# A transformer layer on one core: its steps re-planned, and one score bank moved from the max scores to the exp scores

## The chip, the core and the metric

The kernel runs on one core of a Trainium2 chip, in one launch. The metric is the device time in microseconds, the lower the better. Before the change the median of three runs is 1118.78 us (1116.26 to 1119.11).

## The reference

Inputs are x (16 batches x 512 rows x 128 columns, float32) and the weights. Three blocks follow one another, each with a residual:

```
x = x + 0.5 * ffn(layernorm(x))
x = x + attention(layernorm(x))
x = x + 0.5 * ffn(layernorm(x))

ffn(z)       = (silu(z @ wg.T) * (z @ wu.T)) @ wd.T      hidden size 384, weights are int32 / 127
attention(z) : qkv = z @ qkv_w.T + qkv_b; 16 heads of 8 columns; rotary on q and k
               softmax(q k.T / sqrt(8)) v, then @ proj_w.T + proj_b
```

The softmax has 16 batches x 16 heads x 512 x 512 scores, which is where most of the work lies.

## The kernel before

The program is written out by hand for each engine, with semaphores between them. Each engine runs its own instructions strictly in the order of one common list, `PLAN`, and skips what is not its own.

A batch has 64 score tiles (4 groups of 4 heads, 4 row tiles, 4 heads in a group), each 128x512. Each tile is computed twice by TensorE (PE). The max copy (L708) goes to a `max_ps` bank and VectorE (DVE) reduces it to a negated row maximum (L559). When half of a batch has its maxima, they are transposed (`maxT`, L714), copied by ScalarE (ACT, L510) and placed by DMA as a row of the q operand (`rows`, L387). The exp copy (L696) then comes out with the maximum subtracted, and ACT takes its exponential into `probs` (L488). `pv` (L724) multiplies four probs tiles, from two steps, with v; its column of ones gives the denominators. The operands of a tile occupy one of four strips of 32 rows of the PE array, and the max tile beside an exp tile lies in another strip, since it runs 42 tiles (`LEAD`) ahead: two exps and two maxes can run side by side.

The unit of the plan is a step: exp, max, exp, max, and then the other work of that step. A batch has 32 steps, and pv comes in every second one. `WHEN` lists the rest of a batch's work with its step, counted from the batch's first exp; a value with .5 is put between the two tiles of the next step. So the first feed-forward network (`gate1`, `up1`, `silu1`, `hid1`, `down1`, `ffn1`), qkv and rope of a batch run while earlier batches are in their attention, and the second one (`gate2` to `ffn2`) while the next batch is. `SECOND` delays some work of batch 1. The steps below zero of batches 0 and 1 form a start without exps, and the steps behind the last exp form a tail. `WARM` puts extra matmuls in a few places of start and tail.

PSUM has 8 banks: 3 `max_ps`, 2 `exp_ps`, 1 `pv_ps`, 2 `dense_ps`. Before PE writes a score bank it waits until the bank's last tile has been read:

```
wait(pe, exp_done, n - N_EXP + 1)      # L695
wait(pe, max_done, m - N_MAX + 1)      # L707
```

All other PE work goes to the two dense banks in strict turn: `number_uses` counts the uses, and a use's bank is its number modulo 2 (L252); L688 waits for the bank's last reader. Readers are ACT for transposes, qkv and for the tanh of a gate, DVE for silu (which frees the gate's bank, L595), hid (which frees that of up, L602), ffn1, ffn2, attnAdd and oDiv. GpSimd (POOL) does the normalization, splits, rope and v from copies in SBUF. SyncE (SP) issues the loads, the placing of q and k (`place`), the rows and the store.

Of the kernel before, what the change touches and what calls it, by code (L numbers as in the profile page):

```python
# [13 lines left out]
P = 128  # L14
# [18 lines left out]
N_MAX = 3  # L33
N_EXP = 2
# [6 lines left out]
    ("load", 0, -118), ("stats1", 0, -115), ("stats1", 1, -114), ("aggr1", 0, -113), ("norm1", 0, -105),  # L41
    ("xT1", 0, -87), ("split1", 0, -87),
    ("gate1", 0, -69), ("up1", 0, -69), ("silu1", 0, -68.5), ("hid1", 0, -68),
    ("gate1", 1, -67), ("up1", 1, -67), ("silu1", 1, -66.5), ("hid1", 1, -66),
    ("gate1", 2, -66), ("up1", 2, -65), ("silu1", 2, -65), ("hid1", 2, -64.5),
    ("down1", 0, -63), ("down1", 1, -63), ("ffn1", 0, -62.5), ("down1", 2, -61), ("down1", 3, -61), ("ffn1", 1, -60.5),
    ("stats2", 0, -61), ("stats2", 1, -60), ("aggr2", 0, -59.5), ("norm2", 0, -59), ("res", 0, -58),
    ("xT2", 0, -54), ("qkv", 0, -53), ("qkv", 1, -53), ("qkv", 2, -51), ("qkv", 3, -49),
    ("rope", 0, -47), ("rope", 1, -46), ("rope", 2, -45), ("rope", 3, -43),
    ("kT", 0, -40), ("kSplit", 0, -40), ("qT", 0, -38), ("qSplit", 0, -38),  # L50
    ("place", 0, -32), ("vAug", 0, -31), ("place", 1, -28), ("place", 2, -23), ("place", 3, -16),
    ("neg", 0, -6), ("maxT", 0, -4), ("rows", 0, -4),
    ("neg", 1, 10), ("maxT", 1, 12), ("rows", 1, 12),
    ("oCopy", 0, 16), ("oT", 0, 22), ("oDiv", 0, 22.5),
    ("oCopy", 1, 32), ("oT", 1, 34), ("oDiv", 1, 34.5),
    ("attnT", 0, 37), ("proj", 0, 39), ("attnAdd", 0, 39.5),
    ("stats3", 0, 40), ("stats3", 1, 40.5), ("aggr3", 0, 41), ("norm3", 0, 41),
    ("xT3", 0, 45), ("split3", 0, 45),
    ("gate2", 0, 49), ("up2", 0, 49), ("silu2", 0, 49.5), ("hid2", 0, 50),
    ("gate2", 1, 51), ("up2", 1, 51), ("silu2", 1, 51.5), ("hid2", 1, 52),  # L60
    ("gate2", 2, 52), ("up2", 2, 53), ("silu2", 2, 53), ("hid2", 2, 53.5),
    ("down2", 0, 55), ("down2", 1, 55), ("ffn2", 0, 55.5), ("down2", 2, 57), ("down2", 3, 57), ("ffn2", 1, 57.5), ("store", 0, 58),
# [4 lines left out]
SECOND = {"xT2": 9, "qkv": 9, "rope": 9, "kT": 9, "kSplit": 9, "qT": 9, "qSplit": 9, "vAug": 9, "place": 5}  # L67
# [6 lines left out]
def plan():  # L74

    at = {}
    for b in range(B):
        for what, x, when in WHEN:
            late = SECOND.get(what, 0) if b == 1 else 0
            at.setdefault(STEPS * b + when + late, []).append((what, b, x))  # L80
    for steps in at.values():
        steps.sort(key=lambda st: (st[0] != "pv", st[0] in ("oCopy", "oT", "oDiv")))
# [10 lines left out]
    return out  # L93


PLAN = plan()


WARM = {("gate1", 0, 0): 2, ("xT2", 0, 0): 6, ("kT", 0, 0): 5, ("xT3", B - 1, 0): 6, ("gate2", B - 1, 0): 2}
# [4 lines left out]

def number_uses():


    use, done, gate, stat = {}, {}, {}, {}
    for st in PLAN:
        what, b, x = st  # L110
        if what in DENSE_USERS and not (what.startswith("down") and x % 2):
            use[st] = len(use)
# [9 lines left out]
def macaron_layer(nc, x, qkv_w, qkv_b, proj_w, proj_b, w_gate, w_up, w_down, rope_cos, rope_sin, out):  # L122
    USE, DONE, GATE, STAT = number_uses()
    GATES = list(GATE)
    with ExitStack() as ctx:
# [33 lines left out]
        x_attn = sb("x_attn", [P, T, C])  # L159
# [13 lines left out]
        hid = sb("hid", [P, J, L])  # L173
# [77 lines left out]
        def bank(st):  # L251
            return USE[st] % N_DENSE  # L252

        def wait_read(eng, st):

            eng.wait_ge(dense_read[bank(st)], USE[st] // N_DENSE + 1)
# [23 lines left out]
        def normalize(eng, ns, st):  # L280
# [3 lines left out]
            src = (x_in[b % 2], x_ffn1, x_attn)[n]  # L284
# [247 lines left out]
        def _(dve):  # L532
# [15 lines left out]
            def run(st):  # L548
# [48 lines left out]
                elif what.startswith("hid"):  # L597
# [4 lines left out]
                    nc.vector.tensor_tensor(hid[:, x, :], silu[n % 2][:], dense_ps[k][:],  # L602
                                            ALU.mult).then_inc(dense_read[k], 1)
                elif what.startswith("stats"):
                    n = int(what[-1]) - 1
                    src = (x_in[b % 2], x_ffn1, x_attn)[n]
# [25 lines left out]
                elif what == "attnAdd":  # L632
# [3 lines left out]
                    if b >= 1:  # L636
                        wait_read(dve, ("down2", b - 1, 0))
                        wait_read(dve, ("down2", b - 1, 2))
# [167 lines left out]
```

## Time and profile before

| | us |
|---|---|
| median of three runs | 1118.78 |
| the profiled execution | 1118.75 |
| its span, first to last instruction | 1116.8 |
| PE busy | 1035.4 |
| DVE busy | 896.2 |
| ACT busy | 712.9 |
| POOL busy | 528.2 |

The table gives the time that an engine had at least one instruction under way. Ends of matmuls are modelled, so the figure for PE says more than what it issues. PE's weight loads (PEld) are listed apart, and their waits show where PE's queue stood still.

### The profile page before, as it was taken

To read this page: it belongs to the slowest core of one execution; us is meant where nothing else is said; L and a number is where in the kernel's file an instruction comes from. 1 tells how busy PE (TensorE), PEld (TensorE's weight loads), DVE (VectorE), ACT (ScalarE), POOL (GpSimd) and SP (SyncE) were. 2 spreads that over 40 slices of the span, in tenths; PEclk is the share of its full clock that TensorE was granted. 3 is DMA by queue.
4 is the path that set the end of the run, shared out by engine and by line. 5 is a ranking of instruction groups with operands and counts; after the bars stand their busy time and mean duration, and the time that the engine had idled before them with its cause. 6 is when DMAs were issued, how large, how long until landed. Compare 5 with 4: busy or idle time off the path is not lost. (4 is left out here: it accounts for less than half of the span.)

```text
span 1116.8 us, 18629 instructions
## 1 busy us (share of the span) xinstructions
PE 1035.4 (93%) x6415; PEld 492.8 (44%) x6415; DVE 896.2 (80%) x1869; ACT 712.9 (64%) x1351; POOL 528.2 (47%) x574
## 2 busy tenths in 40 slices
PE   7778989999999999999999999999999999898896
PEld 5434334444444444444444444444444454333334
DVE  4567879888888889888988888898988888888413
ACT  2102767667676767677676767676676767676651
POOL 6444555647381845547282836456372716320200
PEclk9866999999999999999999999999999999999988
DMA  2110202020211102020201112020202011110000
GB/s 65 36 43 1 60 19 58 17 55 17 56 26 46 37 26 57 11 55 26 56 17 52 30 33 49 11 57 25 56 16 56 17 41 32 29 43 11 3 10 9
DMA packets 27325, 38.14 MB, mean 34 GB/s; under 512 B 8096, under 2 KB 9760, under 8 KB 27232
## 3 DMA queue, kind: packets, MB, share of 16 engines
q1 hardware_dynamic: 26656, 36.17, 12.5%
q8 instruction: 51, 0.84, 0.3%
q10 hardware_dynamic: 576, 0.79, 0.3%
q14 instruction: 42, 0.34, 0.1%
HBM read 5.34 MB, written 4.19 MB: 9 GB/s over the span
## 5 line engine op out<-in xcount | busy, mean ns | idle before, releaser
L559 DVE TENSOR_REDUCE neg_max<-max_ps 128x1 f32<-128x512 f32 x1024 | 668.6, 683 | 131.5 <-PE max_ps L708 128.5
L488 ACT ACTIVATE probs<-exp_ps 128x512 f32<-128x512 f32 x1024 | 556.3, 597 | 194.2 <-PE exp_ps L696 193.2
L708 PE MATMUL max_ps<-k_op,q_op 32*128 32x512 f32 x1024 | 326.2, 504 | 10.0 <-DVE neg_max L559 9.0
L696 PE MATMUL exp_ps<-q_op,k_op 32*128 32x512 f32 x1024 | 318.4, 497 | 17.4 <-ACT probs L488 16.3
L724 PE MATMUL pv_ps<-probs,v_aug 128*32 128x512 f32 x2048 | 274.5, 608 | 1.2 <-ACT probs L488 1.2
L696 PEld LDWEIGHTS exp_ps<-q_op,k_op 32*128 32x128 f32 x1024 | 127.1, 182 | 257.0 <-ACT probs L488 181.3
L435 POOL TENSOR_SCALAR var_eps<-mean_var 128x4 f32<-128x4 f32 x48 | 11.8, 245 | 288.4 <-DVE mean_var L623 288.4
L708 PEld LDWEIGHTS max_ps<-k_op,q_op 32*128 32x128 f32 x1024 | 129.6, 184 | 29.4 <-DVE neg_max L559 24.4
L754 PE MATMUL dense_ps<-w_downT,hid 128*128 128x128 f32 x768 | 102.5, 285 | 6.1 <-DVE hid L602 4.5
L754 PEld LDWEIGHTS dense_ps<-w_downT,hid 128*128 128x128 f32 x768 | 91.6, 194 | 21.6 <-issue 15.9
L527 ACT ACTIVATE tanh<-dense_ps 128x512 f32<-128x512 f32 x96 | 57.7, 601 | 63.6 <-PE dense_ps L747 61.6
L461 POOL TENSOR_TENSOR v_aug<-qkv,b_qkv 128x128 f32<-128x128 f32 x64 | 27.9, 467 | 140.0 <-PE pv_ps L724 140.0
L595 DVE SCALAR_TENSOR_TENSOR silu<-tanh,dense_ps 128x512 f32<-128x512 f32 x96 | 65.1, 678 | 24.1 <-ACT tanh L527 24.1
L724 PEld LDWEIGHTS pv_ps<-probs,v_aug 128*32 128x32 f32 x2048 | 40.4, 108 | 63.9 <-issue 58.4
L602 DVE TENSOR_TENSOR hid<-silu,dense_ps 128x512 f32<-128x512 f32 x96 | 65.1, 678 | 1.3
L761 PE MATMUL dense_ps<-w_qkvT,xT 128*128 128x384 f32 x128 | 57.3, 556 | 5.4 <-ACT xT L497 5.4
L437 POOL TENSOR_TENSOR rstd<-var_eps,minus_half 128x4 f32<-128x4 f32 x48 | 49.8, 1038 | 4.0
L290 POOL TENSOR_SCALAR x_hat<-x_in,mean_var,rstd 128x128 f32<-128x128 f32 x60 | 49.5, 839 | 0.6 <-issue 0.6
L290 POOL TENSOR_SCALAR x_hat<-x_ffn,mean_var,rstd 128x128 f32<-128x128 f32 x60 | 47.1, 800 | 3.0 <-issue 3.0
L290 POOL TENSOR_SCALAR x_hat<-x_attn,mean_var,rstd 128x128 f32<-128x128 f32 x60 | 47.1, 799 | 3.0 <-issue 2.8
L330 POOL TENSOR_TENSOR rot_b<-qkv,sin_t 128x512 f32<-128x512 f32 x30 | 44.9, 1521 | 0.0
L319 POOL TENSOR_TENSOR qkv<-qkv,b_qkv 128x1024 f32<-128x1024 f32 x15 | 35.8, 2389 | 14.6 <-ACT qkv L506 14.6
(120 smaller groups left out, 1133.7 us busy)
## 6 DMA issues: line engine op xcount, KB each, us to landing
q_op<-q_hi SPq DMA_DIRECT2D x128, 64.0 KB
k_op<-k_hi SPq DMA_DIRECT2D x120, 64.0 KB
x_in<-L_attn_x SPq DMA_DIRECT2D x16, 256.0 KB, 2.7
q_op<-q_lo SPq DMA_DIRECT2D x64, 64.0 KB
out<-y_out SPq DMA_DIRECT2D x16, 256.0 KB, 2.0
k_op<-k_lo SPq DMA_DIRECT2D x60, 64.0 KB
q_op<-zeros SPq DMA_DIRECT2D x64, 16.0 KB
q_op<-max_rows SPq DMA_DIRECT2D x64, 16.0 KB
```

The source lines that it names most:

```text
L290: ins = ns.tensor_scalar(x_hat[n][:, t, :], src[:, t, :], mean_var[n][:, t, 0:1], rstd[n][:, t:t + 1], ALU.subtract, ALU.mult)
L437: nc.gpsimd.tensor_tensor(rstd[n][:], var_eps[n][:], minus_half[:], ALU.pow).then_inc(rstd_ready[n], 1)
L488: nc.scalar.activation(probs[:, t, hs, :], exp_ps[n % N_EXP][:], ACT.Exp).then_inc(exp_done, 1)
L527: nc.scalar.activation(tanh[:, x, :], dense_ps[bank(st)][:], ACT.Tanh, scale=0.5).then_inc(tanh_ready, 1)
L559: nc.vector.tensor_reduce(neg_max[x // PAIR_TILES][:, t, 4 * half + hs:4 * half + hs + 1], max_ps[m % N_MAX][:], AX_X, ALU.max, negate=Tru ...
L595: nc.vector.scalar_tensor_tensor(silu[n % 2][:], tanh[:, x, :], 1.0, dense_ps[k][:], ALU.add, ALU.mult).then_inc(dense_read[k], 1)
L602: nc.vector.tensor_tensor(hid[:, x, :], silu[n % 2][:], dense_ps[k][:], ALU.mult).then_inc(dense_read[k], 1)
L696: nc.tensor.matmul(exp_ps[n % N_EXP][:], operand["k"][b % 2][head_strip(hs), g, tile(t)], operand["q"][b % 2][head_strip(hs), g, :], start ...
L708: nc.tensor.matmul(max_ps[m % N_MAX][:], operand["q"][b % 2][head_strip(hs), g, tile(t)], operand["k"][b % 2][head_strip(hs), g, :], start ...
L724: ins = nc.tensor.matmul(pv_ps[head_strip(hs), :], v_aug[b % 2][:, t, g, hs, :], probs[:, t, hs, :], start=(x % 8 == 0), stop=(x % 8 == 7))
L754: ins = nc.tensor.matmul(dense_ps[k][:, tile(x)], hid[:, j, tile(x)], w_downT[:, j, :], start=(j == 0), stop=(j == J - 1))
L761: nc.tensor.matmul(dense_ps[k][:, 0:3 * C], xT_2[:, tile(x)], w_qkvT[:], start=True, stop=True).then_inc(dense_ready, 1)
```

## The change

- `N_MAX` goes from 3 to 2 and `N_EXP` from 2 to 3.
- `WHEN` and `SECOND` get other steps. In a batch, `gate2` to `hid2` run from step 53 to 58 (before 49 to 53.5), `down2` in steps 71 and 75 (before 55 and 57), that is two batches behind in the sequence; `gate1` 0 to 2 at -70, -67 and -63 (before -69, -67 and -66); kT and qT at -34 and -33 (before -40 and -38); `oT` 0 at 18 (before 22).
- The dense banks are no longer taken in turn: each use takes the bank whose last reader, by the plan's steps plus 1 or 1.3, ends first.
- `x_attn` gets two buffers, and `hid` one for each network.
- The five warming entries lose that before kT of batch 0.

```diff
-N_MAX = 3
-N_EXP = 2
+N_MAX = 2
+N_EXP = 3
...
-    ("gate1", 0, -69), ("up1", 0, -69), ("silu1", 0, -68.5), ("hid1", 0, -68),
+    ("gate1", 0, -70), ("up1", 0, -69), ("silu1", 0, -69), ("hid1", 0, -68.5),
     ("gate1", 1, -67), ("up1", 1, -67), ("silu1", 1, -66.5), ("hid1", 1, -66),
-    ("gate1", 2, -66), ("up1", 2, -65), ("silu1", 2, -65), ("hid1", 2, -64.5),
-    ("down1", 0, -63), ("down1", 1, -63), ("ffn1", 0, -62.5), ("down1", 2, -61), ("down1", 3, -61), ("ffn1", 1, -60.5),
-    ("stats2", 0, -61), ("stats2", 1, -60), ("aggr2", 0, -59.5), ("norm2", 0, -59), ("res", 0, -58),
-    ("xT2", 0, -54), ("qkv", 0, -53), ("qkv", 1, -53), ("qkv", 2, -51), ("qkv", 3, -49),
-    ("rope", 0, -47), ("rope", 1, -46), ("rope", 2, -45), ("rope", 3, -43),
-    ("kT", 0, -40), ("kSplit", 0, -40), ("qT", 0, -38), ("qSplit", 0, -38),
-    ("place", 0, -32), ("vAug", 0, -31), ("place", 1, -28), ("place", 2, -23), ("place", 3, -16),
+    ("gate1", 2, -63), ("up1", 2, -63), ("silu1", 2, -62.5), ("hid1", 2, -62),
+    ("down1", 0, -61), ("down1", 1, -61), ("ffn1", 0, -60.5), ("down1", 2, -59), ("down1", 3, -59), ("ffn1", 1, -58.5),
+    ("stats2", 0, -60), ("stats2", 1, -58), ("aggr2", 0, -57.5), ("norm2", 0, -57), ("res", 0, -56),
+    ("xT2", 0, -51), ("qkv", 0, -49), ("qkv", 1, -49), ("qkv", 2, -47), ("qkv", 3, -45),
+    ("rope", 0, -43), ("rope", 1, -42), ("rope", 2, -41), ("rope", 3, -40),
+    ("kT", 0, -34), ("kSplit", 0, -34), ("qT", 0, -33), ("qSplit", 0, -33),
+    ("place", 0, -30), ("vAug", 0, -28), ("place", 1, -27), ("place", 2, -22), ("place", 3, -15),
...
-    ("oCopy", 0, 16), ("oT", 0, 22), ("oDiv", 0, 22.5),
+    ("oCopy", 0, 16), ("oT", 0, 18), ("oDiv", 0, 18.5),
     ("oCopy", 1, 32), ("oT", 1, 34), ("oDiv", 1, 34.5),
-    ("attnT", 0, 37), ("proj", 0, 39), ("attnAdd", 0, 39.5),
-    ("stats3", 0, 40), ("stats3", 1, 40.5), ("aggr3", 0, 41), ("norm3", 0, 41),
-    ("xT3", 0, 45), ("split3", 0, 45),
-    ("gate2", 0, 49), ("up2", 0, 49), ("silu2", 0, 49.5), ("hid2", 0, 50),
...
+    ("attnT", 0, 38), ("proj", 0, 41), ("attnAdd", 0, 41.5),
+    ("stats3", 0, 42.5), ("stats3", 1, 43), ("aggr3", 0, 44), ("norm3", 0, 44),
+    ("xT3", 0, 49), ("split3", 0, 49),
+    ("gate2", 0, 53), ("up2", 0, 53), ("silu2", 0, 53.5), ("hid2", 0, 54),
+    ("gate2", 1, 55), ("up2", 1, 55), ("silu2", 1, 55.5), ("hid2", 1, 56),
+    ("gate2", 2, 57), ("up2", 2, 57), ("silu2", 2, 57.5), ("hid2", 2, 58),
+    ("down2", 0, 71), ("down2", 1, 71), ("ffn2", 0, 71.5), ("down2", 2, 75), ("down2", 3, 75), ("ffn2", 1, 75.5), ("store", 0, 76),
...
-SECOND = {"xT2": 9, "qkv": 9, "rope": 9, "kT": 9, "kSplit": 9, "qT": 9, "qSplit": 9, "vAug": 9, "place": 5}
+SECOND = {"xT2": 5, "qkv": 5, "rope": 5, "kT": 5, "kSplit": 5, "qT": 5, "qSplit": 5, "vAug": 5, "place": 4}
...
-WARM = {("gate1", 0, 0): 2, ("xT2", 0, 0): 6, ("kT", 0, 0): 5, ("xT3", B - 1, 0): 6, ("gate2", B - 1, 0): 2}
+WARM = {("gate1", 0, 0): 2, ("xT2", 0, 0): 6, ("xT3", B - 1, 0): 6, ("gate2", B - 1, 0): 2}
...
+def reader(st):
+
+    what, b, x = st
+    if what[:-1] in ("gate", "up"):
+        return ({"gate": "silu", "up": "hid"}[what[:-1]] + what[-1], b, x), 1.3
+    if what.startswith("down"):
+        return ("ffn" + what[-1], b, x // 2), 1.3
+    if what in ("oT", "proj"):
+        return ({"oT": "oDiv", "proj": "attnAdd"}[what], b, x), 1.3
+    return st, 1.0
...
-            use[st] = len(use)
+            k = free.index(min(free))
+            last, later = reader(st)
+            free[k] = TIME[last] + later
+            use[st] = k, uses[k]
+            uses[k] += 1
...
-        x_attn = sb("x_attn", [P, T, C])
+        x_attn = [sb(f"x_attn{k}", [P, T, C]) for k in range(2)]
...
-        hid = sb("hid", [P, J, L])
+        hid = {n: sb(f"hid{n}", [P, J, L]) for n in "12"}
```

## Rows read from the trace of the kernel before

**Rows 1.** The page: span, busy us (share) xcount; groups: busy, mean ns | idle before.
```profile
span 1116.8 us, 18629 instructions
...
PE 1035.4 (93%) x6415; PEld 492.8 (44%) x6415; DVE 896.2 (80%) x1869; ACT 712.9 (64%) x1351; POOL 528.2 (47%) x574
...
L559 DVE TENSOR_REDUCE neg_max<-max_ps 128x1 f32<-128x512 f32 x1024 | 668.6, 683 | 131.5 <-PE max_ps L708 128.5
...
L595 DVE SCALAR_TENSOR_TENSOR silu<-tanh,dense_ps 128x512 f32<-128x512 f32 x96 | 65.1, 678 | 24.1 <-ACT tanh L527 24.1
```

**Rows 2.** Windows: stretch, its us, busy PE, PEld, DVE, ACT, POOL, PEclk, DMA share, GB/s.
```profile
570.00:632.24 62.24, 60.40 (x398) 28.59 (x396) 54.47 (x116) 44.20 (x86) 33.79 (x37) 1.00 0.14 37
...
62.00:104.00 42.00, 31.07 (x68) 14.09 (x69) 28.98 (x51) 4.78 (x9) 19.76 (x17) 0.59 0.05 13
```

**Rows 3.** Waits of the whole span: who for whom, us, times, longest.
```profile
PEld exp_ps L696 <- ACT probs L488: 181.3, 344, 1.2
...
PEld max_ps L708 <- DVE neg_max L559: 24.4, 38, 5.1
```

**Rows 4.** Timeline of PE, a steady batch: start us, us, work, [idle before <-releaser].
```profile
570.07 0.50 PE L747 MATMUL dense_ps<-3_hi,w_gate_hi 128*128 128x512 f32 x1
...
571.68 0.49 PE L696 MATMUL exp_ps<-q_op,k_op 32*128 32x512 f32 x1
...
572.11 1.06 PE L724 MATMUL pv_ps<-probs,v_aug 128*32 128x512 f32 x8
...
577.58 0.50 PE L747 MATMUL dense_ps<-3_hi,w_gate_hi 128*128 128x512 f32 x1 [0.40 <-DVE silu L595]
...
580.64 1.06 PE L724 MATMUL pv_ps<-probs,v_aug 128*32 128x512 f32 x8
...
581.63 0.66 PE L668 MATMUL dense_ps<-ident,oT 128*128 128x128 f32 x4
...
582.66 1.60 PE L754 MATMUL dense_ps<-w_downT,hid 128*128 128x128 f32 x12
...
584.62 1.07 PE L724 MATMUL pv_ps<-probs,v_aug 128*32 128x512 f32 x8
...
632.31 0.50 PE L747 MATMUL dense_ps<-3_hi,w_gate_hi 128*128 128x512 f32 x1
```

**Rows 5.** Timeline of all engines, steps of batch 0 without dense work.
```profile
118.92 1.06 PE L724 MATMUL pv_ps<-probs,v_aug 128*32 128x512 f32 x8
...
121.10 0.49 PE L696 MATMUL exp_ps<-q_op,k_op 32*128 32x512 f32 x1 [0.65 <-ACT probs L488]
...
121.59 0.49 PE L696 MATMUL exp_ps<-q_op,k_op 32*128 32x512 f32 x1
...
121.69 1.09 ACT L488 ACTIVATE probs<-exp_ps 128x512 f32<-128x512 f32 x2 [0.15 <-PE exp_ps L696]
...
122.02 1.06 PE L724 MATMUL pv_ps<-probs,v_aug 128*32 128x512 f32 x8
```

**Rows 6.** Timeline of all engines around step 6 of a steady batch.
```profile
549.67 0.67 DVE L559 TENSOR_REDUCE neg_max<-max_ps 128x1 f32<-128x512 f32 x1
...
549.87 0.50 PE L696 MATMUL exp_ps<-q_op,k_op 32*128 32x512 f32 x1
...
550.40 0.50 PE L708 MATMUL max_ps<-k_op,q_op 32*128 32x512 f32 x1
...
550.83 1.06 PE L724 MATMUL pv_ps<-probs,v_aug 128*32 128x512 f32 x8
```

**Rows 7.** Timeline of DVE ahead of the first exp, and that exp on ACT.
```profile
83.87 2.48 DVE L559 TENSOR_REDUCE neg_max<-max_ps 128x1 f32<-128x512 f32 x4 [1.39 <-PE max_ps L708]
...
105.78 1.09 ACT L488 ACTIVATE probs<-exp_ps 128x512 f32<-128x512 f32 x2 [1.69 <-PE exp_ps L696]
```

**Rows 8.** Timeline of PE in the tail.
```profile
1086.40 1.93 PE L724 MATMUL pv_ps<-probs,v_aug 128*32 128x512 f32 x8 [1.17 <-ACT probs L488]
...
1093.14 2.05 PE L769 MATMUL dense_ps<-w_projT,attnT 128*128 128x128 f32 x8 [0.77 <-ACT attnT L500]
```

## Prediction: what the change does to the time

> **What bounds the kernel now.** I read the page first [rows 1]: PE 93%, DVE 80%, ACT 64% of a span of 1116.8 us; the profiled execution took 1118.75 us, against a median of 1118.78, so no correction is needed. The first exp starts at 105.78 us [rows 7]. Next I looked for the period: the first gate matmul of the second feed-forward network starts at 570.07 and one batch later at 632.31 [rows 4], so 62.24 us. In one such stretch [rows 2] DVE is busy 54.47 us and ACT 44.20 at a granted clock of 1.00. PE's 60.40 is inflated by modelled ends, so I count what it issues. From the distances between starts [rows 4]: a group of two exp and two max matmuls ("a quad") holds PE 0.43 (571.68 to 572.11), pv 0.99, gate plus up 1.61 (570.07 to 571.68), half a down projection 1.53 (582.66 to 584.62 less a quad), four transposes 0.59 (581.63 to 582.66 less a quad). 32 quads, 16 pv, 6 gate/up pairs, 4 downs, 8 sets of transposes make 13.8+15.8+9.7+6.1+4.7 = 50.1; qkv, the two max transposes and proj add about 5.3 (an estimate by their columns from the same rows). So PE issues 55.4 of 62.24 us, DVE works 54.5: neither is saturated. What keeps 7 us per batch open is lock-step: the engines run in program order and a full score bank stops PE with all that is queued behind.
>
> The waits say which bank [rows 3]: PE's loads for exp wait for ACT 181.3 us in 344 places, those for max on DVE 24.4 in 38. In a pair of steps without dense work [rows 5] pv starts at 118.92 and 122.02: 3.10 us, and the second exp goes out at 121.59 when ACT is through; PE's own work (1.85) and DVE's (four reductions in 2.48 [rows 7]) are less than that. This is the wait that the third exp bank removes.
>
> **The change, part by part.** (1) Exp banks 2 to 3: the second exp of a step, index n+1, waits for exp n-2 instead of n-1. ACT is idle by 18 us per batch and stops limiting. (2) Max banks 3 to 2: the second max of a step now waits for the second reduction of the step before; with three it waited for the first. Behind it on PE stand pv, gate, down and the next exps. (3) The plan is spread; bank choice for dense work follows estimated ends; down2 comes some 16 steps later, with its own hid and a second x_attn. No instruction of the steady batch is added or removed.
>
> I priced (1) to (3) together by walking the new order of one batch, with these rules: reduction 0.60 (means of 0.683 overlap by 0.08; four end to end take 2.48 [rows 1, 7]), silu and hid 0.60 (same duration [rows 1]); 0.56 from a score matmul's start to its reader (0.59 from 121.10 to 121.69 in [rows 5], less what ACT itself waited); 0.12 from a reader's pitch to PE's next issue: in [rows 6] the reduction starts at 549.67, the max it frees goes at 550.40, 0.73 = 0.60+0.13. A max alone still holds PE 0.43 (550.40 to 550.83). The other DVE work, 54.5-64x0.61-12x0.60 = 8.3, I gave 0.3 to 0.8 each in its place; exp 0.55 [rows 5].
>
> First the old order, as a test of the rules. Rows 6 is the very wait of (2), still with three banks: the exp went at 549.87, the max behind it at 550.40 and pv at 550.83, because DVE ran statistics between reductions. Walking from 570.07 by the old rules puts the third gate 7.38 us after the first (7.51 in [rows 4]), the pv of step 22 at 10.41 (10.57) and the down at 12.44 (12.59). So the walk is 0.15 short at each, 1.2% at the end, with no constant fitted to these places.
>
> Now the new order. In a bare pair: both maxes at 0, reductions end at 1.16 and 1.76, PE is through with pv at 1.43 and sends exp, max, exp, but the second max waits until 1.88. The exp wait it replaces ended at 1.79 (0.58+2x0.545+0.12). So the removed wait is followed 0.09 later by the new one; repeated, the bare pair settles at 3.32 instead of 3.10. Where the plan puts DVE work between the two reductions of a step (silu, oDiv, ffn, attnAdd), the next step's second max moves by the full duration: after silu, the quads of steps 23 and 25 are split by 1.04, after oDiv in 3 and 19 by 0.5 and 1.4, and gate/up or pv stands behind. With three banks the bank that counts is that of the first reduction, ahead of that work. The second maxes go out at (steps 0 to 31, us) 0, 1.88, 3.90, 6.38, 9.04, 10.71, 12.65, 14.86, 16.85, 19.01, 20.74, 23.01, 24.95, 27.16, 28.81, 30.40, 32.20, 34.08, 35.75, 37.78, 40.45, 41.87, 43.91, 46.39, 48.41, 50.89, 52.91, 55.69, 57.57, 59.97, 61.99, 64.46, and the following batch is aligned at 65.9. PE then stands still 10.5 us per batch instead of 7. The spreading is in this walk already. By itself it brings little: taking for each pair of steps the largest of PE, DVE and ACT work by the same prices and summing gives 60.0 us for the old plan and 59.3 for the new, so leveling saves about 0.7. Bounds of the period: 59.3 (every wait hidden) and 67.5 (the walk plus 2.5%); I take 65.9, since the same walk reproduces the old rows.
>
> **The sum.** Eleven full batches (2 to 12): 11x3.7 = +41. Before the first exp, 42 maxes go out alone, at a granted clock of 0.59 [rows 2]; DVE there does four reductions and idles 1.39 [rows 7]. Two banks at that clock turn over once in about 0.86+0.60+0.12 = 1.58 per two tiles instead of 1.24; a third of it hides behind x_in's load and the qkv matmuls, and one gate pair fewer stands ahead of step 0: +3, bounds -3 and +8. Batches 0 and 1: +3 (the full penalty less 3 us of down2 which they no longer hold). Batches 13 and 14, with less dense work: +5. Batch 15: a bare-pair loss over 11 steps and the down2 of batch 13, against 21 steps without any max, where the third exp bank shortens pairs by 0.3: 0. The tail: down2 of batch 14 now stands ahead of proj (2.05 at the end, at lower clock [rows 8]), mostly under the copy that proj awaits: +1. Together 53: 1118.75+53 = 1172. Own range, with periods of 64.5 to 67.5 and the ends of the edges: 1143 to 1190.
>
> The Trainium skill, page "TensorE: Matmul & The Clock Gate", section "A second HAM failure mode: psum-queue depth-cycling", says that cycling through PSUM banks can idle PE often enough for its clock to fall between bursts. The trace shows a granted 1.00 through the steady batches with waits of 0.3 to 1.4 us in them [rows 2, 3], so by the trace it doesn't happen; by the page more such waits could bring it, which is the fourth rival below.
>
> **Rivals.**
> A, partly absorbed: the walk double-counts staggered quads; only the steps after silu and oDiv pay (six places of 0.3 to 0.6 us, some 2 us per batch). Speaks for it: DVE idles 7.8 us per batch and can catch up. Against: the match on old rows. Time: 1118.75+13x1.6 = 1140.
> B, the other side: the exp wait (181.3 us, most of what PE waits) is what counts, and ACT now keeps ahead; PE uses its open time down to a period of 60 (the pair sum), decided by whether the second reduction of a step is done before PE arrives at the next quad, that is at under 1.8 us after the last. That holds for steps of gate/up or down (2.04 and 1.96 long in [rows 4]), not for pv alone (1.43). Time: 1118.75-13x2.2-2 = 1088.
> C, no change: spreading gives back exactly what the bank costs, for which the pair sums (60.0 and 59.3) are the only support: 1118.
> D, the clock falls in part of each batch: a pv that took 1.06 took 1.93 in the tail at a lower clock [rows 4, 8]; three gate/up pairs and three pv at that ratio cost (4.8+3.0)x0.82 = 6.5 more per batch: 1172+13x6.5 = 1257.
> That the change doesn't do what it says (the dense banks chosen badly by the estimates, so that PE waits for a hid where a silu's bank was free) would show as dense waits; by the plan's steps the uses in 2, 26, 28 and 30 each get the bank that silu frees. It is contained in D's chance.
>
> **Chances.** Forecast (1143 to 1190) 0.70; A (1125 to 1143) 0.14; B 0.07; C 0.04; D and the like 0.05. The range 1135 to 1190 leaves out B, C, a third of A and D. A difference of 0.3% (3.4 us) is about what can be told from no change. Slower: 0.70+0.14+0.05 = 0.89 and a part of C, 0.90; same 0.03; faster 0.07.
>
> **What would show it.** Period of gate starts near 66; PE's loads for max waiting on DVE from 24 to well over 100 us, its loads for exp on ACT well under 181; a bare pair of steps at 3.3; the second max of the step after a silu 1 us behind its exp; a first exp at 107 to 110. If the exp waits vanish and the max waits stay below 60 us in all, step (2) of my pricing is wrong; if the period is 66 but the edges differ, only the terms of 3 and 5 are.

## The result, and the profile after

The changed kernel takes 1221.88 us (median, 1214.41 to 1224.44 in 4 runs) against 1117.55 us for the kernel before in the same job: a ratio of 1.0931, 95% interval 1.0879 to 1.0983. The direction is as forecast, the size is about twice what was forecast: +104 us where the prediction had +53, and outside its range. Executions fall into a fast and a slower state, and ratios here compare fast ones alone, while medians and ranges are over all. The profiled execution took 1224.44 us, its span is 1222.4; that is 105.6 more than the span before.

The page of the changed kernel: busy us (share of the span) and instructions, the granted clock of TensorE in 40 slices, the chain by engine, and three groups (busy us, mean ns | idle us before, and what ended it).

```profile
span 1222.4 us, 18609 instructions
...
PE 1096.1 (90%) x6405; PEld 515.2 (42%) x6405; DVE 916.6 (75%) x1869; ACT 712.3 (58%) x1351; POOL 526.0 (43%) x574
...
PEclk9756799999999999999999999999999999778699
...
PE 60%; DVE 24%; issue 5%; ACT 1%; DVEq 0%
...
L576 DVE TENSOR_REDUCE neg_max<-max_ps 128x1 f32<-128x512 f32 x1024 | 675.5, 684 | 227.2 <-PE max_ps L725 221.1
...
L725 PE MATMUL max_ps<-k_op,q_op 32*128 32x512 f32 x1024 | 382.1, 523 | 73.9 <-DVE neg_max L576 69.6
```

A reduction takes 684 ns where it took 683 [rows 1], and DVE stands idle 227.2 us before its reductions where it stood 131.5. The clock row of the kernel before is

```profile
PEclk9866999999999999999999999999999999999988
```

so both fall at the beginning, and the changed kernel also near its end (7, 7, 8 and 6), where the kernel before has two 8s in its last slices.

The waits of the changed kernel over the whole span: who for whom, us, times, longest.

```profile
PEld max_ps L725 <- DVE neg_max L576: 154.5, 234, 4.1
PEld exp_ps L713 <- ACT probs L505: 131.3, 192, 1.0
```

Against [rows 3], the waits for a max bank rose from 24.4 us in 38 places to 154.5 in 234, and those for an exp bank fell only from 181.3 to 131.3, although there is a bank more.

Windows of the changed kernel: a full batch from exp to exp; the start as in [rows 2]; batch 14; batch 15. Columns: stretch, its us, busy us (x instructions) of PE, PEld, DVE, ACT, POOL, the granted clock, DMA share, GB/s.

```profile
585.80:653.40 67.60, 62.77 (x397) 29.78 (x397) 56.00 (x116) 44.17 (x86) 33.68 (x37) 1.00 0.13 34
62.00:104.00 42.00, 34.09 (x66) 14.88 (x65) 27.98 (x50) 4.27 (x8) 21.23 (x19) 0.55 0.08 20
...
1062.40:1135.00 72.60, 63.67 (x330) 24.80 (x329) 48.51 (x91) 39.14 (x73) 9.88 (x15) 0.78 0.11 28
1135.00:1194.30 59.30, 52.95 (x283) 20.98 (x283) 22.94 (x48) 38.18 (x73) 6.29 (x8) 0.86 0.02 6
```

Batch 14 of the kernel before:

```profile
972.20:1028.60 56.40, 51.05 (x333) 21.42 (x332) 47.99 (x92) 38.96 (x73) 7.99 (x12) 1.00 0.14 36
```

A full batch of 62.24 us [rows 2] now takes 67.5 at the same granted 1.00. Batch 14 has less dense work than a full one and takes longer, 72.6 us at a granted 0.78, where it took 56.4 at 1.00. From the starts of the exps, stretch by stretch, in the two profiled executions:

| stretch | before, us | after, us | difference | forecast |
|---|---|---|---|---|
| start to the first exp | 105.8 | 106.3 | +0.5 | +3 |
| batches 0 and 1 | 122.4 | 140.2 | +17.8 | +3 |
| batches 2 to 12 | 684.6 | 747.4 | +62.8 | +41 |
| batches 13 and 14 | 115.9 | 141.1 | +25.2 | +5 |
| batch 15 | 57.7 | 59.3 | +1.6 | 0 |
| tail | 30.4 | 28.1 | -2.3 | +1 |

So the miss has two parts: 22 us in the full batches, and 35 us in the four batches around them that have steps without dense work ("light" steps from here on).

### The profile page after: what moved, and what is told of

The parts are those of the page before. It is cut to its first block, busy times and chain, and to the rows that moved or that the text cites. A ratio compares the mean times of both kernels' runs of the same rounds, so it can differ in the third digit from the quotient of the medians.

```text
span 1222.4 us, 18609 instructions
## 1 busy us (share of the span) xinstructions
PE 1096.1 (90%) x6405; PEld 515.2 (42%) x6405; DVE 916.6 (75%) x1869; ACT 712.3 (58%) x1351; POOL 526.0 (43%) x574
## 4 chain that ended last, share of the span: by engine, by line
PE 60%; DVE 24%; issue 5%; ACT 1%; DVEq 0%
PE pv_ps L741 15%; DVE neg_max L576 14%; PE exp_ps L713 12%; PE dense_ps L764 10%; PE max_ps L725 9%; PE dense_ps L771 6%; DVE silu L612 3%; PE dense_ps L685 3%; PE dense_ps L778 2%; DVE hid L619 2%; PE dense_ps L731 1%; PE dense_ps L786 1%; DVE max_parts L588 1%; DVE x_attn L657 1%; DVE attn L605 1%
## 5 line engine op out<-in xcount | busy, mean ns | idle before, releaser
L576 DVE TENSOR_REDUCE neg_max<-max_ps 128x1 f32<-128x512 f32 x1024 | 675.5, 684 | 227.2 <-PE max_ps L725 221.1
L725 PE MATMUL max_ps<-k_op,q_op 32*128 32x512 f32 x1024 | 382.1, 523 | 73.9 <-DVE neg_max L576 69.6
L741 PE MATMUL pv_ps<-probs,v_aug 128*32 128x512 f32 x2048 | 287.7, 635 | 1.2 <-ACT probs L505 1.2
L713 PE MATMUL exp_ps<-q_op,k_op 32*128 32x512 f32 x1024 | 281.8, 511 | 2.6 <-ACT probs L505 2.5
L725 PEld LDWEIGHTS max_ps<-k_op,q_op 32*128 32x128 f32 x1024 | 148.6, 191 | 161.5 <-DVE neg_max L576 154.5
L713 PEld LDWEIGHTS exp_ps<-q_op,k_op 32*128 32x128 f32 x1024 | 108.1, 188 | 220.9 <-ACT probs L505 131.3
L544 ACT ACTIVATE tanh<-dense_ps 128x512 f32<-128x512 f32 x96 | 57.7, 601 | 74.0 <-PE dense_ps L764 74.0
L320 POOL CAST k_hi<-k_whole 128x512 fp32r<-128x512 f32 x15 | 9.2, 611 | 194.5 <-ACT k_whole L511 194.5
L741 PEld LDWEIGHTS pv_ps<-probs,v_aug 128*32 128x32 f32 x2048 | 40.9, 109 | 66.6 <-issue 56.2
L778 PE MATMUL dense_ps<-w_qkvT,xT 128*128 128x384 f32 x128 | 54.6, 531 | 1.3 <-ACT xT L514 0.8
```

The costliest lines, as they stand in the source:

```text
L544: nc.scalar.activation(tanh[:, x, :], dense_ps[bank(st)][:], ACT.Tanh, scale=0.5).then_inc(tanh_ready, 1)
L576: nc.vector.tensor_reduce(neg_max[x // PAIR_TILES][:, t, 4 * half + hs:4 * half + hs + 1], max_ps[m % N_MAX][:], AX_X, ALU.max, negate=Tru ...
L713: nc.tensor.matmul(exp_ps[n % N_EXP][:], operand["k"][b % 2][head_strip(hs), g, tile(t)], operand["q"][b % 2][head_strip(hs), g, :], start ...
L725: nc.tensor.matmul(max_ps[m % N_MAX][:], operand["q"][b % 2][head_strip(hs), g, tile(t)], operand["k"][b % 2][head_strip(hs), g, :], start ...
L741: ins = nc.tensor.matmul(pv_ps[head_strip(hs), :], v_aug[b % 2][:, t, g, hs, :], probs[:, t, hs, :], start=(x % 8 == 0), stop=(x % 8 == 7))
L778: nc.tensor.matmul(dense_ps[k][:, 0:3 * C], xT_2[:, tile(x)], w_qkvT[:], start=True, stop=True).then_inc(dense_ready, 1)
```

## The experiments

### What the plan does, and what the banks do

The first run is the changed kernel with the old counts of banks, the second the kernel before with the new counts.

```
first (changed kernel)      second (kernel before)
-N_MAX = 2                  -N_MAX = 3
-N_EXP = 3                  -N_EXP = 2
+N_MAX = 3                  +N_MAX = 2
+N_EXP = 2                  +N_EXP = 3
```

> The changed kernel with its new plan, dense banks and buffers, but three max banks and two exp banks as before. Theory 1 (the second max of a step waiting for the second reduction is the cause, and it costs most in the steps with little dense work, where the clock falls too): the loss goes with the banks; full batches of 61 to 63 us, all batches at a granted clock near 1.00, 1105 to 1130 us. Rival 1 (the new plan is the cause: down2 stacked on other work, gates waiting for silu): most of the loss stays, 1180 us or more. Rival 2 (the two add only together): 1130 to 1180.

Measured: 1118.57 us (1116.48 to 1134.94, 10 runs), ratio 1.0007 (0.9992 to 1.0022).

> The kernel before with only the bank numbers changed: two max banks, three exp banks, old plan. Theory 1: nearly the whole loss is there, full batches of 66 to 69 us, light steps at a fallen clock in batches 0, 13 and 14, 1190 to 1230 us. Rival 1 (the plan is the cause): 1100 to 1140 us. Rival 2: 1140 to 1190.

Measured: 1213.08 us (1211.15 to 1215.27), ratio 1.0858 (1.0842 to 1.0874).

With three max banks the plan changes the time by less than can be told; with the old plan the two max banks bring 95.5 of the 104.3 us (1213.08 against 1117.55). The two together cost 8.8 us more than the banks alone (1221.88 against 1213.08, with intervals of the ratios that just don't meet), so the plan does cost something beside two max banks; a later run shows by what. Windows of one full batch, the new plan with the old banks:

```profile
534.80:596.60 61.80, 60.03 (x398) 28.58 (x396) 54.69 (x116) 43.98 (x85) 33.72 (x37) 1.00 0.15 37
```

and the old plan with the new banks:

```profile
580.20:647.10 66.90, 63.07 (x396) 29.72 (x396) 54.87 (x116) 44.49 (x84) 33.75 (x36) 1.00 0.13 35
```

The first is 0.4 us below the 62.2 of the kernel before (the prediction had about 0.7 for the leveling), the second 4.7 above it. In the first run the first exp comes at 101.6 us instead of 105.8: the plan takes 4 us out of the start and 5 out of batches 2 to 12, and gives about as much back in the batches around them, most of it in batches 0 (2.2) and 15 (4.1, at a granted 0.83 instead of 0.92).

Is the exp bank worth anything? The kernel before with one max bank fewer, and no exp bank more:

```
-N_MAX = 3
+N_MAX = 2
```

> The kernel before with two max banks and two exp banks; the eighth bank lies idle. This prices the third exp bank. Theory 1 (with two max banks the exp wait ends at 1.79 us, in front of the max wait at 1.88, so the third exp bank is worth next to nothing): within 1% of the run with two max and three exp banks, 1205 to 1225 us. Rival (the third exp bank gives much, which the missing max bank hides): 1240 us or more.

Measured: 1228.31 us (1215.41 to 1228.91), ratio 1.0965 (1.0904 to 1.1025). Its undisturbed full batches take 66.9 us, those with a dip of the clock 68.1; a window of one of the latter, whose clock column is the one to look at:

```profile
654.50:722.50 68.00, 65.12 (x398) 31.32 (x397) 54.83 (x116) 44.53 (x84) 33.76 (x36) 0.97 0.13 34
```

66.9 is what three exp banks gave too. So in a full batch the third exp bank is worth nothing while there are two max banks. That fits the walk of the prediction, in which the wait for the second exp ends at 1.79 us and that for the second max at 1.88; a bare pair takes 3.33 us in this run too. The 15 us between the two runs lie elsewhere, 10.9 of them in batch 15 (72.0 us against 61.1), where most steps have no max; its granted clock is 0.69 against 0.84 there, and bank and clock are not told apart.

### Is it the time of the reductions?

The changed kernel with each reduction over 256 of its 512 columns, and the exp scaled by 1/64 so that no value overflows; half of each row is left out of its maximum.

```
-... max_ps[m % N_MAX][:],
+... max_ps[m % N_MAX][:, 0:L // 2],
```

> The changed kernel with each reduction over 256 of the 512 columns, and the exponential of a 64th of the scores so that all stays finite: a reduction costs about half, nothing else changes. Theory 1: the second max is free 1.2 to 1.3 us after the quad instead of 1.9, ahead of PE; the max waits vanish, the clock stays at 1.00, full batches of 59 to 62 us, 1050 to 1100 us. Rival 1 (plan, dense waits): above 1150 us, since silu, hid, gate and down2 are what they were.

Measured: 1082.55 us (1078.86 and 1086.24), ratio 0.9689 (0.9650 to 0.9728). The reductions, a full batch and batch 14:

```profile
L576 DVE TENSOR_REDUCE neg_max<-max_ps 128x1 f32<-128x256 f32 x1024 | 404.5, 419 | 350.9 <-PE max_ps L725 349.1
...
528.00:587.70 59.70, 58.52 (x398) 28.00 (x398) 38.54 (x116) 43.64 (x85) 33.66 (x36) 1.00 0.15 40
936.60:991.30 54.70, 51.06 (x330) 22.51 (x322) 31.48 (x90) 38.23 (x75) 10.44 (x15) 1.00 0.14 37
```

With a reduction of 419 ns, two max banks are below the kernel before. Alone this run would not tell the ring from DVE's total work, which it shortens too; together with the bank counts above, where DVE's work is the same, it says that the ring of two banks with one reduction after the other sets the time, in the full batches and in the light ones.

### The light steps, and the clock

A pair of steps without dense work in batch 0 of the changed kernel (timeline: start us, us, engine, work, [idle before <-releaser]), late in the batch:

```profile
156.85 1.06 PE L741 MATMUL pv_ps<-probs,v_aug 128*32 128x512 f32 x8
157.84 0.50 PE L713 MATMUL exp_ps<-q_op,k_op 32*128 32x512 f32 x1
...
158.41 2.57 DVE L576 TENSOR_REDUCE neg_max<-max_ps 128x1 f32<-128x512 f32 x4 [0.77 <-PE max_ps L725]
...
159.75 0.50 PE L725 MATMUL max_ps<-k_op,q_op 32*128 32x512 f32 x1
160.18 1.07 PE L741 MATMUL pv_ps<-probs,v_aug 128*32 128x512 f32 x8
```

and a pair of the same kind earlier in the same batch:

```profile
131.02 0.79 PE L725 MATMUL max_ps<-k_op,q_op 32*128 32x512 f32 x1
...
131.74 1.94 PE L741 MATMUL pv_ps<-probs,v_aug 128*32 128x512 f32 x8
...
133.61 0.79 PE L713 MATMUL exp_ps<-q_op,k_op 32*128 32x512 f32 x1
...
134.47 1.29 DVE L576 TENSOR_REDUCE neg_max<-max_ps 128x1 f32<-128x512 f32 x2 [0.46 <-PE max_ps L725]
...
135.22 0.79 PE L725 MATMUL max_ps<-k_op,q_op 32*128 32x512 f32 x1 [0.39 <-DVE neg_max L576]
...
135.81 0.79 PE L725 MATMUL max_ps<-k_op,q_op 32*128 32x512 f32 x1
```

The first pair takes 160.18 - 156.85 = 3.33 us, where the prediction had 3.32 and [rows 5] 3.10. The second takes 135.81 - 131.02 = 4.79 us: the pv group is 1.94 instead of 1.06, a score matmul 0.79 instead of 0.50, at a granted 0.50. The 1.46 us between the two are 0.88 of pv and twice the 0.29 of a score matmul: in the ring of two banks a longer matmul stands between the release of a bank and the next reduction, and behind that comes pv, slower too. Against the 3.10 of three banks at 2.4 GHz a pair thus loses 0.2 us at 2.4 GHz and 1.7 at 1.2 GHz. How long a bare pair with three max banks takes at 1.2 GHz no trace shows, so how much of the 1.46 is the ring's and how much any order would pay stays open. Batches 0, 1, 13 and 14 are at a granted 0.85, 0.95, 0.93 and 0.78; in the kernel before they are at 0.96, 1.00, 1.00 and 1.00, and in the new plan with the old banks batch 14 is at 1.00 throughout.

The Trainium skill, "TensorE: Matmul & The Clock Gate", section "A second HAM failure mode: psum-queue depth-cycling", describes a kernel in which cycling through PSUM banks idles PE between groups so often that the clock goes back and forth. The trace agrees for the batches with light steps: the granted clock goes between its two levels within batch 0 and within batch 14, with 3.33 and 4.79 us for a pair of the same kind. It hardly does for the full batches: eight of eleven are at 1.00, and batches 3, 10 and 12 have one dip each that costs 1.4 to 1.6 us.

Two attempts to mend the clock with extra matmuls did not tell the clock from the loop. In the first, the second exp matmul of each light step is issued three times:

```
+for _ in range(REPEATS * ((b, x) in LIGHT)):
+    nc.tensor.matmul(exp_ps[n % N_EXP][:], ...)
```

> The changed kernel; in each step ahead of which PE had only pv or nothing besides the quad, the second exp matmul is issued two extra times into its own bank before the real one: PE has work where it would wait for the max bank. Theory 1 with the clock as second part (in batches 0, 1, 13, 14, 15 the idle time in light steps lets the clock fall, and at the lower clock a light pair takes 5.8 us instead of 3.3): the clock comes back to about 1.00 in those batches, batch 14 takes 57 to 62 us instead of 72.6, 1165 to 1195 us in all. Rival (light pairs are slow for another reason, a row's placing or DVE): clock and time as they were, 1215 us or more.

Measured: 1245.33 us (1236.33 to 1248.20), ratio 1.1133 (1.1087 to 1.1178). The repeats stand on the path themselves (68.9 us per full batch), and batch 14 still takes 72.6 us at 0.81. The expectation missed. In the second, one matmul of 128 rows and 384 columns is added in 27 light steps of batches 0, 1, 13, 14 and 15:

```
+if (b, x) in LIGHT:
+    keep_warm(exp_ps[n % N_EXP], 1)
```

> The changed kernel; in 27 light steps of batches 0, 1, 13, 14 and 15 one extra matmul of all 128 rows by 384 columns is issued into the next exp bank ahead of the second exp, into PE's idle time. Theory 2 (idle time in light steps let the clock fall, and the low clock keeps the pair at 5.8 us): the clock is 1.00 again in batch 14, which takes 58 to 64 us instead of 72.6; 1195 to 1212 us. Rival A (the clock falls for lack of work in the strips but the time is the max wait's own): the clock rises and the time stays. Rival B (the extra matmuls do not hold the clock): both stay, 1220 us or more, as with the repeated exps.

Measured: 1229.45 us (1215.63 to 1245.11), ratio 1.0921 (1.0856 to 1.0985). The ratio rests on the two lower of four executions (1215.63 and 1224.99), both above the expected range; what follows is read from the longest, 1245.11. The clock of batch 14 rises from 0.78 to 0.91, but the batch takes 71.8 us: a bare pair with the extra matmul is 4.12 us at 2.4 GHz instead of 3.33, and 6.49 at 1.2 GHz instead of 4.79. In batches 0 and 15 the clock fell further instead (0.79 and 0.80, with 79.5 and 70.4 us). The filler took what the clock gave back, and more, so this run says nothing of how much the clock alone costs.

The next run separates the light batches from the full ones and gives the third bank by stage. It is the changed kernel with the splits two steps later (the run with 1207.6 us, below; the expectation says "one step", the edit is from -88 to -86), whose third exp bank goes to the maxima in the start and in batches 0, 1, 13, 14 and 15:

```
+LIGHT = (-1, 0, 1, 13, 14, 15)
...
+        own = [(what, 0), (what, 1)]
+        if what == ("max" if now in LIGHT else "exp"):
+            own.append(lent)
```

> The changed kernel with the batch splits one step later (1207.6 us), and its third exp bank given to the row maxima wherever the steps are light: in the start and in batches 0, 1, 13, 14 and 15. In batches 2 to 12 there are two max and three exp banks, as in the changed kernel. Theory (outside the full batches the time was lost because two max banks make the light steps wait in a loop in which the granted clock falls, about 40 us in batches 0, 1, 13 and 14): those batches come out at 60 to 62 us and at a clock near 1.00, the full batches stay at 66 to 67, and the time is 1163 to 1172 us. Rival: the light steps are slow for another reason that the plan brings, they stay where they are, and the time stays above 1195.

Measured: 1168.55 us (1167.63 to 1168.96), ratio 1.0452 (1.0437 to 1.0467), in the middle of what the theory gave. Its windows, a full batch, batch 0 and batch 14:

```profile
557.30:623.80 66.50, 62.27 (x397) 29.40 (x397) 55.07 (x116) 44.08 (x86) 33.62 (x37) 1.00 0.14 35
102.00:163.30 61.30, 55.16 (x337) 23.54 (x337) 50.41 (x100) 41.93 (x80) 28.67 (x31) 0.94 0.13 33
...
1016.40:1073.20 56.80, 50.56 (x332) 20.98 (x330) 47.69 (x92) 39.38 (x74) 10.50 (x15) 1.00 0.14 36
```

and those of the kernel from which it differs by nothing but the lent bank and the order in which banks are handed out, a full batch and batch 14:

```profile
576.00:642.60 66.60, 62.35 (x397) 29.48 (x397) 55.14 (x116) 44.15 (x86) 33.70 (x37) 1.00 0.13 35
1041.80:1112.90 71.10, 60.71 (x330) 24.71 (x330) 48.42 (x91) 38.85 (x74) 10.48 (x15) 0.86 0.11 28
```

The full batches stay, batch 14 loses 14.3 us and its clock is whole. All in all 39.0 us (1207.60 - 1168.55) come from the third max bank missing outside the full batches: 5.1 ahead of the first exp, 8.9 in batch 0, 4.6 in batch 1, 6.7 in batch 13, 14.3 in batch 14. Loop and clock are taken away together here. An estimate of the clock's part in the changed kernel itself: by their granted clocks batches 0, 1, 13 and 14 were at the low level for about 70 us (21, 7, 10 and 32), before for about 5; 65 us more, in pairs of 4.79 that lose 1.46 each, are some 20 us of the 43 that these batches lost. It is on the low side if dense work loses more: the full batches at 0.98, about 3 us at the low level, lost 1.4 to 1.6 each. The remaining 23 or less is about what the loop costs at a whole clock, four times the 5.3 of a full batch.

### The full batches: where the second max waits, and for what

In the new order silu, division and the other two-operand work of DVE ("half-step items") stand between the two reductions of a step. This run puts them behind the second:

```
-            if n % 2:
-                out += at.get(step - 0.5, [])
...
-        out += at.get(step, [])
+        out += at.get(step - 0.5, []) + at.get(step, [])
```

> The changed kernel, with everything that the plan puts between the two tiles of a step (silu, oDiv, the ffn additions, attnAdd, a stats or aggr) moved behind the second tile of that step. Theory 1 (the second max waits for the second reduction and so for all DVE work ahead of it): the split of the quads after a silu falls from 1.07 us to about 0.45, in three pairs of steps and after oDiv; dense work that waits for silu starts 0.6 later in four places; full batches of 65.5 to 66.5 us instead of 67.5, 1190 to 1210 us. Rival (the place of this work does not count, only its sum): 67.5 and 1222 us as before.

Measured: 1204.79 us (1202.11 to 1210.67), ratio 1.0789 (1.0748 to 1.0829). Most full batches take 66.2 to 66.6 us, and the second max of the steps after a silu goes out 0.48 and 0.18 us after the first instead of 1.07. That is 0.9 to 1.3 us per batch, and not all of it hangs on this place: the edit also shortens the wait of DVE's cast that is shown next (cast and subtraction take 0.97 to 1.26 us together, instead of 1.36 and 0.37 without a wait). The place itself is worth less than about 1 us: an item that no longer delays the second bank delays the first one of the next step.

A comparison of the second maxes with the forecast's walk, step by step in batch 7, shows it 0.45 us early in step 1, within 0.2 in step 11 (walk 23.01, measured 22.84) and 0.9 late in step 12 (24.95, measured 25.86). Timeline of DVE and POOL of the changed kernel there, and PE's next max:

```profile
608.41 1.27 POOL L322 TENSOR_TENSOR 1_lo<-1_whole,1_hi 128x512 fp32r<-128x512 f32 x1
608.55 1.17 DVE L588 CAST max_parts<-neg_max 128x32 fp32r<-128x32 f32 x1
609.75 0.19 DVE L590 TENSOR_TENSOR max_parts<-neg_max,max_parts 128x32 fp32r<-128x32 f32 x1
609.86 0.68 DVE L576 TENSOR_REDUCE neg_max<-max_ps 128x1 f32<-128x512 f32 x1
...
611.58 0.50 PE L725 MATMUL max_ps<-k_op,q_op 32*128 32x512 f32 x1 [0.48 <-DVE neg_max L576]
```

A cast of 32 columns takes 1.17 us and ends at 609.72, when GpSimd's subtraction of the split ends (609.68). The pair of cast and subtraction on DVE is held like this in batches 0 to 12 and in the start; in batches 1 and 5 it is the second of the two (1.22 and 1.25 us). The kernel before has it once in batch 0 (1.08) and ahead of the first exp, in its own timeline of DVE and POOL:

```profile
90.01 2.37 POOL L326 TENSOR_TENSOR rot_a<-qkv,cos_t 128x1024 f32<-128x1024 f32 x1
90.26 2.16 DVE L571 CAST max_parts<-neg_max 128x32 fp32r<-128x32 f32 x1
92.34 2.94 POOL L330 TENSOR_TENSOR rot_b<-qkv,sin_t 128x512 f32<-128x512 f32 x2
92.45 1.43 DVE L573 TENSOR_TENSOR max_parts<-neg_max,max_parts 128x32 fp32r<-128x32 f32 x1
93.80 1.87 DVE L559 TENSOR_REDUCE neg_max<-max_ps 128x1 f32<-128x512 f32 x3
```

Each DVE line ends where a GpSimd instruction ends (92.42 and 92.38, 93.88 and half way through the two at 92.34), but the reductions at 93.80 run beside GpSimd at their usual length. The Trainium skill, "SBUF — State Buffer", section "Who interferes with whom", has it that a DVE instruction with two SBUF inputs contends with a GpSimd one that reads SBUF, that a cast can do so as well, a reduction not, and that whoever comes first holds the other off for the whole instruction. The trace agrees, with 1.17 against 0.18 us.

The test moves GpSimd's work, not DVE's:

```
-    ("xT1", 0, -88), ("split1", 0, -88),
+    ("xT1", 0, -86), ("split1", 0, -86),
```

> The changed kernel with xT1 and split1 two steps later (step 10 of a batch instead of 8). In the changed kernel the cast that begins neg (0.18 us elsewhere) took 1.17 us in step 10, up to the end of GpSimd's lo part of split1 (608.41 to 609.68; the cast 608.55 to 609.72), and the step after waited. Theory 3 (the cast and the two-operand GpSimd instruction exclude each other): the cast is back at 0.18, full batches of 66.4 to 66.9 us instead of 67.5, about 1210 us. Rival (the cast is slow for another reason, or its delay is made up): 67.5 and 1222 us.

Measured: 1207.60 us (1206.09 to 1216.11), ratio 1.0827 (1.0773 to 1.0881); a full batch takes 66.5 to 66.6 us. The same place in it:

```profile
598.74 0.18 DVE L588 CAST max_parts<-neg_max 128x32 fp32r<-128x32 f32 x1
598.95 0.19 DVE L590 TENSOR_TENSOR max_parts<-neg_max,max_parts 128x32 fp32r<-128x32 f32 x1
...
599.72 1.27 POOL L322 TENSOR_TENSOR 1_lo<-1_whole,1_hi 128x512 fp32r<-128x512 f32 x1
```

The cast is 0.18 again and the batch 1.0 us shorter. Without the held cast the new plan with the new banks is no longer above the old plan with them (1207.60 against 1213.08, with intervals that overlap), so what the plan cost beside two max banks goes with the place of the splits. In the new plan with the old banks no cast of a full batch is held by more than 0.4 us: there DVE isn't at this place when GpSimd starts.

### A bank lent where it is idle

The runs so far say that a max bank is worth much and an exp bank something only where no max is left. So the kernel before hands its score banks out by least recent use, and from step 12 of batch 15 on, where no max is left, the exps may use all five. (`LENT_END` is 984, the first exp of that step; `LENT_START` is 0 in this run and 38 in the next two.)

```
+        if what == "max":
+            allowed = maxes + exps if n < LENT_START else maxes
+        else:
+            allowed = exps + maxes if n >= LENT_END else exps
```

> Kernel before, with the score banks handed out by least recent use, and from the twelfth step of the last batch on, where no row maximum is left, the exp scores may use all five score banks. Theory (the exp bank's release is what paces a bare pair: 3.09 us with two exp banks in the last steps of the kernel before, 2.66 with three in the changed kernel): the last 19 steps lose up to 0.43 us each that has no other wait, some 3 to 8 us in all, so 1110 to 1115 us, about 1113. Rival: the last steps wait for ScalarE itself, whose exps can't come closer, and the time stays at 1117 to 1118.

Measured: 1111.60 us (1110.44 to 1112.80), ratio 0.9950 (0.9931 to 0.9969). The last pairs of this kernel on PE:

```profile
1075.12 1.07 PE L760 MATMUL pv_ps<-probs,v_aug 128*32 128x512 f32 x8 [1.17 <-ACT probs L524]
...
1077.78 1.07 PE L760 MATMUL pv_ps<-probs,v_aug 128*32 128x512 f32 x8 [1.16 <-ACT probs L524]
```

and of the kernel before:

```profile
1076.11 1.06 PE L724 MATMUL pv_ps<-probs,v_aug 128*32 128x512 f32 x8
...
1079.20 1.06 PE L724 MATMUL pv_ps<-probs,v_aug 128*32 128x512 f32 x8
...
1081.37 1.28 PE L696 MATMUL exp_ps<-q_op,k_op 32*128 32x512 f32 x2 [0.67 <-ACT probs L488]
1082.58 1.94 PE L724 MATMUL pv_ps<-probs,v_aug 128*32 128x512 f32 x8
```

A pair takes 2.66 us against 3.09, and the next one of the kernel before 3.38, with the clock falling in it; batch 15 takes 52.1 us instead of 57.7, and its clock is 1.00 instead of 0.92. The expectation took its 0.43 us per step; it is per pair, some 4 us over the 20 steps. The rest of the 5.6 us would then be the clock's, an estimate that no run tests. Next, the first 38 maxes may also use the two exp banks:

> As the run before it, and the first 38 max scores, which come before any exp score, may also use the two exp banks. Theory: the matmuls of the start run ahead of the reductions into five banks instead of three, and the first exp comes 1 to 3 us earlier than at 105.8 of the span; 1109 to 1114 us in all. Rival: the start is bound by the reductions' own queue or by the projections, the first exp stays at 105.8, and the time is that of the run before it.

Measured: 1107.70 us (1106.04 to 1109.05), ratio 0.9911 (0.9889 to 0.9933). The first exp comes at 99.5 us instead of 105.3, more than the 1 to 3 us that were expected, and the time is below the expected range. Last, the same in the changed plan, with three max and two exp banks and the splits two steps later:

> The changed kernel's plan with three max and two exp banks (1118.6 us alone), batch splits one step later (worth 1 us a batch with two max banks), and the lent banks of the two runs before it. Theory: the split's step matters little with three max banks (within 3 us either way), and the lending gives 4 to 7 us: 1110 to 1115. Rival: the plan's batches are 61.8 against 62.2, so if the lending pays in both the time is lower than that of the run before it by up to 5 us, 1105 to 1110; if it does not pay, 1116 to 1119.

Measured: 1103.86 us (1102.09 to 1108.79), ratio 0.9872 (0.9845 to 0.9899). This version beats both kernels, by 1.3% and 9.7%. It is below both expectations. Its full batches take 61.6 us against 62.2, which is 7 us over eleven of them, and the batches around them give part of that back (batches 13 and 14 take 3.3 us more, batch 15 3.1). Against the run before it the median is 3.8 us lower, but one execution of six (1108.79) is not, and the intervals of the two ratios overlap: that the spread plan pays here is likely, not shown.

## Why the prediction was wrong in size

The four steps between the kernels, from medians of several jobs (the kernel before had 1117.16 to 1117.72 in them): the plan alone +1.0 (1118.57 against 1117.55); two max and three exp banks in the full batches +50.0 (1168.55 against 1118.57); the same in all else +39.0 (1207.60); the splits two steps earlier, and with them the held cast, +14.3 (1221.88). In the profiled executions the cast makes 11 of that, 1.0 in each full batch, and three dips of the clock make 4.6. The four steps add up to the 104.3 measured by construction; what they say is which change carries which part. Against the prediction, step by step:

- **What bounds the kernel now**: right. The lock-step of banks and program order decides. With the reductions halved the same order falls to 59.7 us per batch. (Where the prediction sets the falling clock aside it reads waits "of 0.3 to 1.4 us" in the steady batches from [rows 2, 3]; these rows have a window and the waits of the whole span, the longest 1.2 and 5.1.)
- **Step (1), ACT stops limiting**: wrong. The exp waits are still 131.3 us, and with two exp banks the full batch is the same 66.9. The walk priced it better than the words: it let the wait for the second max, to 1.88, follow 0.09 us behind the exp wait that ended at 1.79, so it counted no gain in the full batches, and there was none.
- **Step (2), the second max waits for the second reduction**: right, with the price of a bare pair (3.32 forecast, 3.33 measured) and of the split after a silu (1.04 forecast, 0.92 to 1.08 measured).
- **The period of 65.9** is the first term that was mis-sized: 67.5, so 5.3 per full batch instead of 3.7. Of the 1.6, 1.0 is DVE's cast held by GpSimd's split (0.18 counted, 1.17 measured). The walk had DVE's small items at 0.3 to 0.8 without asking what GpSimd does at that moment, though the held cast of the start is in the trace of before. The other 0.6 is spread over the walk: with the cast freed its error runs from -0.45 in step 1 to +0.19 in step 31 and +0.65 at the next step 0, and which item carries it I did not settle. Three dips of the clock add 4.6.
- **Batches 0 and 1, +3, and 13 and 14, +5** are the second term, and the greater miss: +43 instead of +8. The prediction scaled the penalty of a full batch down, by down2 or by "less dense work". The loop cost no less there, about 5 us per batch at a whole clock (batch 1 took 66.9 us at 1.00 with the old plan and two max banks, against 62.2), and in these batches the clock fell, so that a bare pair cost 1.7 us more and not 0.2: some 20 of the 43 by the estimate above. The walk held all matmuls at their 2.4 GHz durations.
- **Start, +3**: measured +0.5, made of two larger numbers of opposite sign: the new plan brings the first exp 4.2 us earlier (101.6), and the missing bank costs 4.7 (106.3 against 101.6; 5.1 by the run with the lent bank).
- **Batch 15, 0, and the tail, +1**: +1.6 and -2.3. The tail gained because its clock was 1.00, where the tail of before had matmuls at the low level: proj's eight took 1.06 us instead of 2.05 [rows 8].

```profile
1199.68 1.06 PE L786 MATMUL dense_ps<-w_projT,attnT 128*128 128x128 f32 x8
```

Of the rivals, A, B and C fell with the run of the old banks in the new plan, and with the period. D was set aside with the argument that steady batches run at 1.00 with waits in them. That holds for eight of eleven full batches, and it says nothing of the light ones: D's mechanism is real but sits in batches 0, 1, 13 and 14, where the prediction had not looked for it. That was the wrong inference: [rows 2] show one full batch at 1.00, and beside it the start at 0.59, where single maxes go through the ring. The clock differs from stretch to stretch, and a full batch does not stand for a light one. Of the signs named ahead, the max waits, the bare pair and the split after silu came as forecast; the period near 66 and a first exp at 107 to 110 did not, and the exp waits fell less than the argument needed.

## What to carry to other kernels

When a ring of buffers is made shallower, price it first in the stretches with the least other work on the waiting engine, at both levels of the clock: there the ring alone set the pace here, and there the clock fell. Lend a buffer between two rings by stage, and not for the whole kernel: at the ends, where one of the two users is idle, it gave 0.9%, and 1.3% together with the spread plan, where the permanent move of one bank, with that plan, cost 9.3%. And before an item of VectorE gets a duration in a plan, look at what GpSimd runs at that moment.

## What the runs showed of the hardware that I had not expected

- A VectorE cast of 128x32 took 1.17 us instead of 0.18 when a GpSimd instruction with two operands had started 0.14 us before, and ended with it; a subtraction with two operands was held in the same way (1.25 instead of 0.19). Reductions of scores beside GpSimd kept their length.
- A pair of steps of the same kind took 3.33 us at 2.4 GHz and 4.79 at 1.2 GHz (pv 1.06 and 1.94, a score matmul 0.50 and 0.79): the difference of 1.46 us is that of one pv and two score matmuls, the whole of what in the ring of two banks stands one behind the other.
- The granted clock followed the depth of a ring: with the third exp bank given to the maxima in the light batches, batch 14 went from a granted 0.86 to 1.00 and from 71.1 to 56.8 us.
